# Mean subtraction of the feed-forward norm on ACT instead of VectorE, its absolute maximum one batch later

## What was changed

VectorE's `y = x1 - mean` becomes `y = mean - x1` on ACT (an Identity activation with scale -1 and the mean as bias, new function `centred`); the sign goes into the factor that turns `y` into integers (-QB instead of QB). ACT does it for batch b-3 at the end of loop pass b, for batch 4 ahead of the second silu pair, and for batches 5 to 7 in the feed-forward loop. The absolute maximum moves from the residual steps to the head of the token steps, so VectorE runs it one `finish` later.

```diff
--- before.py
+++ after.py
@@ -415,6 +415,13 @@
                 if b >= LEAD:
                     tokens(b - LEAD, early_tokens)
 
+            def centred(b):
+                u = b % 2
+                act.wait_ge(mv2_ok, b + 1)
+                after(act, yq_ok, b - 1)
+                nc.scalar.activation(y[:, u, :], x1[:, b, :], ACT.Identity, bias=mv2[:, u, 0:1], scale=-1.0
+                                     ).then_inc(y_ok, 1)
+
             def exps(b, j):
                 n = NJ * b + j
                 act.wait_ge(expo_ok, n + 1)
@@ -444,6 +451,8 @@
                 if b + 2 < B:
                     for j in range(1, NJ):
                         exps(b + 2, j)
+                if b >= 3:
+                    centred(b - 3)
                 if b == 1:
                     head_pairs(6, 8)
                 elif b < LAST - 1:
@@ -495,6 +504,7 @@
             silu(0, 0)
             silu(0, 1)
             square(LAST)
+            centred(LAST - 3)
             silu(1, 0)
             silu(1, 1)
             round_weight(2)
@@ -511,6 +521,9 @@
                     silu(i + 3, 1)
                 if i >= 0:
                     clipped(i)
+                if i < 2:
+                    centred(i + B - 2)
+                if i >= 0:
                     restored(i)
             last_half()
             act.wait_ge(hqtp_ok, B)
@@ -991,26 +1004,23 @@
                     nc.vector.bn_stats(stats2[:, u, :], x1[:, b, :]).then_inc(stats2_ok, 1)
                 elif n == 4:
                     dve.wait_ge(stats2_ok, b + 1)
+                    after(dve, y_ok, b - 1)
                     nc.vector.bn_aggr(mv2[:, u, :], stats2[:, u, :]).then_inc(mv2_ok, 1)
-                elif n == 5:
-                    dve.wait_ge(mv2_ok, b + 1)
-                    nc.vector.tensor_scalar(y[:, u, :], x1[:, b, :], mv2[:, u, 0:1], None, ALU.subtract
-                                            ).then_inc(y_ok, 1)
-                elif n == 6:
-                    dve.wait_ge(y_ok, b + 1)
-                    nc.vector.tensor_reduce(tiny[:, u, 0:1], y[:, u, :], AX.X, ALU.max, apply_absolute_value=True
-                                            ).then_inc(ymax_ok, 1)
 
             def token_step(b, n):
 
                 u = b % 2
                 ti = tiny[:, u, :]
                 if n == 0:
+                    dve.wait_ge(y_ok, b + 1)
+                    nc.vector.tensor_reduce(ti[:, 0:1], y[:, u, :], AX.X, ALU.max, apply_absolute_value=True
+                                            ).then_inc(ymax_ok, 1)
+                elif n == 1:
                     dve.wait_ge(rstd2_ok, b + 1)
                     dve.wait_ge(ymax_ok, b + 1)
                     nc.vector.tensor_scalar(ti[:, 1:2], ti[:, 0:1], rstd2[:, u:u + 1], EPS_Q, ALU.mult, ALU.max
                                             ).then_inc(yclip_ok, 1)
-                elif n == 1:
+                elif n == 2:
                     dve.wait_ge(yclip_ok, b + 1)
                     nc.vector.reciprocal(ti[:, 2:3], ti[:, 1:2]).then_inc(yrec_ok, 1)
 
@@ -1020,17 +1030,17 @@
                         dve.wait_ge(wprod_ok, 1)
                     nc.vector.tensor_scalar(osc[:, b:b + 1], ti[:, 1:2], wprod[:, 0:1], None, ALU.mult
                                             ).then_inc(yk_ok, 1)
-                elif n == 2:
+                elif n == 3:
                     dve.wait_ge(yrec_ok, b + 1)
                     nc.vector.tensor_scalar(hfloor[:, b:b + 1], ti[:, 2:3], wscale[:, 1:2], EPS_Q * QB * 32.0,
                                             ALU.mult, ALU.mult).then_inc(yk_ok, 1)
-                    nc.vector.tensor_scalar(ti[:, 3:4], ti[:, 2:3], rstd2[:, u:u + 1], QB, ALU.mult, ALU.mult
+                    nc.vector.tensor_scalar(ti[:, 3:4], ti[:, 2:3], rstd2[:, u:u + 1], -QB, ALU.mult, ALU.mult
                                             ).then_inc(yk_ok, 1)
-                elif n == 3:
+                elif n == 4:
                     dve.wait_ge(yk_ok, 4 * (b + 1))
                     nc.vector.tensor_scalar(yq[:, u, :], y[:, u, :], ti[:, 3:4], MAGIC, ALU.mult, ALU.add
                                             ).then_inc(yq_ok, 1)
-                elif n == 4:
+                elif n == 5:
                     dve.wait_ge(yq_ok, b + 1)
                     nc.vector.tensor_scalar(xq[:, b, :], yq[:, u, :], MAGIC, QB - 1, ALU.subtract, ALU.min
                                             ).then_inc(xq_ok, 1)
```

## The program it belongs to

```python
def _layernorm(x, axis=-1, eps=1e-05):
    m = jnp.mean(x, axis=axis, keepdims=True)
    v = jnp.var(x, axis=axis, keepdims=True)
    return (x - m) / jnp.sqrt(v + eps)
def act_quant(x, bits=8):
    qb = float(2 ** (bits - 1))
    scale = qb / jnp.clip(jnp.max(jnp.abs(x), axis=-1, keepdims=True), EPS)
    xq = jnp.clip(jnp.round(x * scale), -qb, qb - 1) / scale
...
x = x + _mlstm_forward(_layernorm(x), ctx, ctx, Wi, bi, Wf, bf, ln_scale)
h = _layernorm(x)
gate, up = bitlinear(h, w_gate), bitlinear(h, w_up)   # act_quant(h) @ ternary(w).T, 256 -> 1024
x = x + h_bitlinear(silu(gate) * up, w_down)          # Hadamard, act_quant, 1024 -> 256
```

## The kernel as it stood

| | |
|---|---|
| time, median of 3 runs | 150.62 us |
| profiled execution: time, span | 149.98 us, 148.2 us |
| busy: TensorE, VectorE, ACT, GpSimd | 119.3, 119.2, 96.0, 73.9 us |
| 53 to 61 us: TensorE, VectorE, ACT busy of 8.00 | 6.99, 7.97, 6.88 us |
| 87.3 to 97.7 us: TensorE, VectorE, ACT busy of 10.40 | 5.16, 10.23, 4.17 us |
| granted TensorE clock, mean | 0.977 |

### Its profile

How to read it: one execution, slowest core, us unless ns; L and a number is a source line. 1 busy time by engine, 2 the same in 40 slices (tenths; PEclk the granted TensorE clock), 3 DMA queues, 4 the chain that set the end, 5 groups by cost and what they waited for, 6 DMA issues and landing times.

```text
span 148.2 us, 3229 instructions
## 1 busy us (share of the span) xinstructions
PE 119.3 (81%) x1161; PEld 78.0 (53%) x1161; DVE 119.2 (80%) x308; ACT 96.0 (65%) x140; POOL 73.9 (50%) x88
## 2 busy tenths in 40 slices
PE   6999999888988887887863857467979797978952
PEld 2359547553645643445331426167666676758831
DVE  5895473567549899999998999998999989695671
ACT  6604594498697898977598622804858484876670
POOL 7070054102955759797979959717243426070000
PEclk9999999999999999999999599977999999999999
DMA  4999998100000000000000000000010110101102
GB/s 121 384 425 407 351 249 79 14 0 7 0 0 7 0 0 4 0 0 9 0 0 0 0 0 0 0 4 0 0 38 0 35 41 1 35 0 40 35 0 71
DMA packets 3507, 8.73 MB, mean 59 GB/s; under 512 B 824, under 2 KB 2408, under 8 KB 2852
## 3 DMA queue, kind: packets, MB, share of 16 engines
q1 hardware_dynamic: 2724, 4.99, 10.6%
q10 hardware_dynamic: 576, 3.42, 6.7%
q0 software_dynamic: 192, 0.12, 0.8%
HBM read 6.90 MB, written 1.05 MB: 54 GB/s over the span
## 4 chain that ended last, share of the span: by engine, by line
PE 25%; DVE 15%; ACT 7%; issue 5%; DVEq 0%; ACTq 0%
PE pair L802 9%; PE pair L777 7%; PE pair L841 4%; PE pair L814 2%; ACT qt L463 2%; DVE ftiny L1075 2%; ACT dt L469 2%; PE pair L716 2%; DVE dt L1060 1%; DVE pair L1053 1%; DVE dt L1068 1%; ACT wf L457 1%; ACT xqt L406 1%; PE pair L694 1%; DVE qt L1053 1%
## 5 line engine op out<-in xcount | busy, mean ns | idle before, releaser
L954 DVE TENSOR_TENSOR cmat<-pair,dt 128x512 f32<-128x512 f32 x32 | 20.4, 685 | 11.1 <-ACT dt L422 6.1
L556 POOL TENSOR_TENSOR small<-small,mhalf 128x16 f32<-128x16 f32 x8 | 24.4, 3047 | 8.9 <-DVE small L981 8.9
L777 PE MATMUL pair<-wq,xqt 128*128 128x512 bf16 x64 | 17.1, 387 | 8.0 <-ACT xqt L406 4.5
L422 ACT ACTIVATE dt<-pair 128x512 f32<-128x512 f32 x32 | 18.4, 606 | 5.6 <-PE pair L666 3.3
L802 PE MATMUL pair<-second,dt 128*128 128x128 f32 x128 | 17.2, 291 | 4.5 <-DVE dt L1068 3.6
L802 PEld LDWEIGHTS pair<-second,dt 128*128 128x128 f32 x128 | 16.4, 202 | 6.6 <-issue 4.5
L589 POOL TENSOR_TENSOR dt<-dt 128x512 f32<-128x512 f32 x8 | 10.0, 1265 | 12.8 <-DVE dt L1060 12.8
L483 ACT ACTIVATE wf<-pair 128x1024 bf16<-128x1024 bf16 x7 | 7.2, 1023 | 13.7 <-PE pair L814 13.7
L457 ACT ACTIVATE wf<-pair,gsc 128x512 f32<-128x512 f32 x16 | 10.9, 687 | 5.7 <-PE pair L777 5.7
L589 POOL TENSOR_TENSOR cmat<-cmat 128x512 f32<-128x512 f32 x8 | 10.4, 1325 | 8.2 <-DVE cmat L1060 8.2
L777 PEld LDWEIGHTS pair<-wq,xqt 128*128 128x128 bf16 x64 | 5.2, 98 | 16.2 <-ACT xqt L406 6.9
(11 more groups left out here) (134 smaller groups left out, 270.5 us busy)
## 6 DMA issues: line engine op xcount, KB each, us to landing
vaug<-ctx_in_dram SPq DMA_DIRECT2D x1, 1095.5 KB, 9.6
x<-x_in_dram SPq DMA_DIRECT2D x2, 512.0 KB, 5.5
ctxt<-ctxt_in_dram SPq DMA_DIRECT2D x1, 1024.0 KB, 8.1
wf<-wg_in_dram ACTq DMA_DIRECT2D x1, 1024.0 KB, 5.7
wf<-wu_in_dram ACTq DMA_DIRECT2D x1, 1024.0 KB, 9.7
wf<-wd_in_dram ACTq DMA_DIRECT2D x1, 1024.0 KB, 15.7
out_dram<-outb SPq DMA_DIRECT2D x8, 128.0 KB, 1.9
grhs<-indb SPq DMA_DIRECT2D x1, 384.0 KB
```

Of the source, the lines that this page charges most:

```text
L422: nc.scalar.activation(dt_[:, n % (2 * NJ), :], expo_bank[n % 2][:, :], ACT.Exp).then_inc(exp_ok, 1)
L556: nc.gpsimd.tensor_tensor(small[:, u, 7, :], small[:, u, 4, :], mhalf[:, :], ALU.pow).then_inc(hfac_ok, 1)
L777: last = nc.tensor.matmul(to[:, :], xqt[:, b, c, :], wq[n][:, I * c + 512 * hf:I * c + 512 * hf + 512], start=(c == 0), stop=(c == EC - 1))
L954: nc.vector.tensor_tensor(cmat[:, j, :], qk_bank[j][:, :], dt_[:, (NJ * b + j) % (2 * NJ), :], ALU.mult).then_inc(c_ok, 1)
```

## A guess before measuring

ACT and VectorE bind the attention loop, then VectorE alone carries the chain from 81.6 to 97.7 us. Terms +0.3 (loop), +0.28 (batch 4) and -0.6 (finishing passes) sum to about zero: 150.8 us, range 149.6 to 152.0.

## Timing with the edit

Change in run time: +1.4%.

The changed kernel took 152.31 and 152.81 us against a median of 150.48 us before: ratio 1.0137 (95% interval 1.0089 to 1.0185); two more runs, 154.95 and 155.07 us, in which TensorE's granted clock was lower (0.944 and 0.922 over the run), are left out of that ratio.

A forecast was written before the change was run, and what follows sets the result against it.

The forecast's parts named there:

- the maxima come one batch later: VectorE's absolute maxima: they stay on VectorE, one batch later, while its eight subtractions of 348 ns go; no wait priced.
- ACT's price: Attention loop: ACT grows about 0.28 us in each of batches 3 to 5, evacuation of batch 6 about 0.84 us later.
- What was to come back: End of attention loop: about 0.5 us regained as values and gate products run close together, leaving about +0.3.
- the centring of batch 4: Behind the loop: it stands on the chain between token copy (76.81) and silu (77.09), +0.28 us.
- two finishing passes without the subtraction: Chain behind the loop: each loses a subtraction (0.27 and 0.28 us), about 0.3 with the wait behind it: -0.6 us.
- Towards faster: Attention loop: VectorE alone sets the pace, 0.3 us per pass over batches 4 to 6 shows; about 149.4 us, chance 0.28.
- Towards slower: None of the 0.84 us comes back, TensorE runs one more Hadamard step at low clock; 152.6 us, chance 0.36.

## Review

### Why the prediction was wrong

The prediction was no change, 150.8 us (149.6 to 152.0); the change made the kernel 1.4% slower, 152.3 us against 150.2.

**The main cause.** In the attention loop the change puts ACT's centring of a batch at the end of ACT's pass, behind the four exponentials, while VectorE needs the centred tile already at the head of its finishing pass, for the absolute maximum. So VectorE, which had no idle time there, waits (1.24, 0.19 and 0.77 us), and from then on it keeps to ACT's pace; and ACT, nearly as full, takes 0.40 us longer for each of three passes (evacuations 6.44 instead of 6.04 us apart). The loop grows by 2.05 us and everything behind it by 0.05 us. With the centrings of the loop moved ahead of the square, where ACT had waited 0.70 us or more for TensorE, 0.12 us of the 2.05 us was left and the kernel took 150.75 us against 150.23. The two halves were also run singly: the kernel before with one added wait of VectorE on ACT's fourth exponential, no work moved, lost 0.99 us in the loop (151.54 us); the kernel before with ACT's new work alone, its result read by nobody, lost 1.10 us (151.12 us).

**The step that failed: no wait was counted.** The prediction went through what the centring adds to ACT and takes from VectorE, but not through when the centred tile is ready and when VectorE asks for it. The trace of before gave it: VectorE began the token steps of batch 0, at whose head the maximum was to go, at 53.14 us, and ACT's last exponential of that pass, behind which the centring was to stand, started at 53.83 us.

```profile
53.14 0.20 DVE L1011 TENSOR_SCALAR tiny<-tiny,rstd 128x1 f32<-128x1 f32 x1
...
53.83 0.60 ACT L422 ACTIVATE dt<-pair 128x512 f32<-128x512 f32 x1 [0.21 <-PE pair L676]
```

The prediction noted only that the maxima come one batch later, and put the wait at nothing without a reason; it measured 1.24 us in that pass. Each of the two nearly full schedules was priced as if it ran by itself.

**ACT's price was too low.** It was put at 0.28 us a batch, the spacing of a square and a copy of about the same size. It measured 0.40 us (54.44 to 54.84), so the loop's three cost 1.2 us instead of 0.84. The square and the copy read PSUM and take no operand tile; the centring reads SBUF and takes the mean as a bias from a tile. The groups by line of before show that both lengthen an operation (busy us, mean ns of one | idle before):

```profile
L389 ACT ACTIVATE cmat<-pair,first 128x128 f32<-128x128 f32 x1 | 0.4, 367 | 1.8 <-PE pair L628 1.8
L391 ACT ACTIVATE cmat<-cmat 128x128 f32<-128x128 f32 x1 | 0.3, 310 | 0.0
L427 ACT ACTIVATE enm<-pair 128x128 f32<-128x128 f32 x1 | 0.3, 272 | 0.0
```

From PSUM (`pair`) without an operand tile it is 272 ns, from SBUF 310 ns, and from PSUM with a bias from the tile `first` 367 ns: about 0.04 us for the source and 0.1 us for the operand, which together are about the 0.12 us that were missing. These are single operations, and no run changed only one of the two. The Trainium skill (VectorE: DVE Perf Modes, section The TRN2 errata — SBUF-src ops pay a fixed extra latency per instruction) gives ScalarE a fixed cost of 224 cycles from SBUF and 172 from PSUM, at 1.2 GHz a difference of 0.04 us as an estimate. The trace agrees with that difference (310 against 272 ns), so the source is the smaller part of the gap.

**What was to come back did not.** About 0.5 us of ACT's delay was to be regained because TensorE's values and gate products of batch 7 would run closer together. With ACT's work alone the evacuation of batch 7 came 1.10 us later, for 1.2 us of centrings ahead of it: only about 0.1 us came back.

**Behind the loop the terms were about right, and one was missing.** Forecast were +0.28 us for the centring of batch 4 and -0.6 us for two finishing passes without the subtraction. In the changed kernel the step from the evacuation of batch 7 to the first pass grew by 0.36 us, the first pass took 5.43 us instead of 5.95 (84.08 to 89.51, before 81.55 to 87.50) and the second 2.99 instead of 3.29. But between the two passes 0.45 us went again (6.56 instead of 6.11 us), 0.23 us of it in a longer weight quantisation on VectorE (1.12 instead of 0.89 us); the prediction had nothing there. Up to the end of the kernel the sum was +0.05 us instead of -0.3. The loss of the change isn't in this part: with batches 4 to 7 back on VectorE, the maximum left at its new place, the kernel took 153.32 us.

**The two other outcomes named.** Towards faster, VectorE's relief (0.3 us a pass) was to show in the loop. With all waits for the centred tile gone, VectorE's steps from weighting to weighting were 7.04, 6.23 and 6.79 us, against 7.11, 6.09 and 6.74 before: no relief. Towards slower, nothing of ACT's delay was to come back and TensorE was to run one more Hadamard step at the low clock, which gave 152.6 us. That is near the measured 152.3, in part by luck: almost nothing came back, as it said, but the granted clock fell behind the loop in the traces of both kernels, and that part was only 0.05 us longer.

### What to carry to other kernels

When work moves from one engine to another, set the time at which the result is ready beside the time at which it is first asked for, pass by pass, before adding up busy times: the place in the receiving engine's order decided here, and a single late operand tied two engines without gaps into one chain. Put the moved work where the receiving engine already waits: here the loop's centrings cost 2.05 us at the end of ACT's pass and 0.12 us in front of its wait for TensorE. And price it by a row with the same kind of source (SBUF or PSUM) and of operands.

### What the runs showed of the hardware

Without its subtraction VectorE's finishing pass did not get shorter in the loop, because another operation grew. In the kernel with the centring moved ahead of the square, the residual add (two SBUF inputs) took 0.92, 0.86 and 0.92 us behind the last three weightings, against 0.41 before. Each time it had started 0.08 us behind a GpSimd multiply, and it ended 0.28 us after that multiply did: in the first two rows the multiply runs from 60.55 to 61.27 us and the add from 60.63 to 61.55. In the kernel before (last two rows) the add started first, took 0.41 us, and the multiply took 0.84 us instead of 0.72:

```profile
60.55 0.72 POOL L576 TENSOR_TENSOR hln<-hn,second 128x256 f32<-128x256 f32 x1
60.63 0.92 DVE L1001 TENSOR_TENSOR x<-x,hln 128x256 f32<-128x256 f32 x1
...
60.56 0.41 DVE L988 TENSOR_TENSOR x<-x,hln 128x256 f32<-128x256 f32 x1
60.68 0.84 POOL L563 TENSOR_TENSOR hln<-hn,second 128x256 f32<-128x256 f32 x1
```

So the wait is shown as length of the operation, not as idle time. The Trainium skill (SBUF — State Buffer, section Who interferes with whom) says that a VectorE instruction with two SBUF inputs contends with a GpSimd instruction that reads SBUF, over a port pair that the two engines share, and that the order of issue decides who blocks. These rows agree on who is held back; the engine that comes second isn't held for the whole time, since the add, 0.41 us long by itself, ended only 0.28 us after the multiply. This was read from the traces and not tested by a run of its own.
